# Cross-attention and ternary feed-forward: unrolled per batch, scores as one plain float32 product, z on ScalarE, one engine for the tail

**Profiler page.** One profiled execution on the slowest core, in us unless ns is written; L12 is line 12 of the kernel. 1 busy time (PEld: TensorE's weight loads), 2 busy tenths in 40 slices (PEclk: granted clock), 3 DMA queues, 4 the chain that ended last, 5 costly groups with the idle time before them and its releaser, 6 DMA issues.

```text
span 109.7 us, 2525 instructions
## 1 busy us (share of the span) xinstructions
PE 97.3 (89%) x713; PEld 88.5 (81%) x713; DVE 90.4 (82%) x237; ACT 61.6 (56%) x160; POOL 67.5 (62%) x116
## 2 busy tenths in 40 slices
PE   6969869979969699989998998999999999899940
PEld 6958759969949699869988997979999989878510
DVE  0255996788899999999999999999999888779730
ACT  4013938935640849557693966768593465518220
POOL 4042463856987675878688687957977552207440
PEclk9999999999999999999999999999999999999998
DMA  3999679996135817253737455375604400000775
GB/s 78 276 342 356 170 197 305 229 282 198 68 70 213 261 31 174 106 149 131 197 99 264 129 151 141 139 207 158 195 9 140 126 15 0 0 6 8 236 259 167
DMA packets 6856, 17.23 MB, mean 157 GB/s; under 512 B 976, under 2 KB 1312, under 8 KB 6848
## 3 DMA queue, kind: packets, MB, share of 16 engines
q1 hardware_dynamic: 6848, 17.13, 53.0%
HBM read 15.29 MB, written 1.84 MB: 156 GB/s over the span
## 4 chain that ended last, share of the span: by engine, by line
DVE 35%; PE 29%; issue 17%; POOL 5%; ACT 4%; DMA 3%; DVEq 2%; POOLq 1%; ACTq 0%
PE ps_o_t L428 6%; DVE xn L659 5%; PE ps_att L401 4%; DVE q_t_lo L643 4%; PE ps_scores L368 4%; DMA x_sb<-xr 3%; DVE stats L727 3%; DVE x_sb L763 3%; DVE z L652 3%; DVE stats L668 3%; PE ps_scores L446 3%; DVE neg_max L689 3%; PE ps_q_t L388 2%; DVE xn_t_lo L636 2%; DVE mv L672 2%
## 5 line engine op out<-in xcount | busy, mean ns | idle before, releaser
L298 POOL TENSOR_TENSOR ctx_t_lo<-ctx_t_sb,ctx_t_hi 128x750 fp32r<-128x750 f32 x15 | 24.8, 1650 | 1.7 <-ACT ctx_t_hi L528 1.7
L428 PE MATMUL ps_o_t<-probs_t,ctx_sb 125*128 125x112 f32 x192 | 24.0, 275 | 0.0
L428 PEld LDWEIGHTS ps_o_t<-probs_t,ctx_sb 125*128 125x128 f32 x192 | 22.7, 192 | 0.0
L548 ACT ACTIVATE probs<-ps_scores,neg_max 112x375 f32<-112x375 f32 x16 | 9.2, 574 | 15.3 <-DVE neg_max L689 15.3
L652 DVE TENSOR_SCALAR z<-x_sb,mv,rstd 112x256 f32<-112x256 f32 (+1 forms) x16 | 16.4, 1026 | 1.4 <-issue 1.1
L555 ACT ACTIVATE y_t<-ps_z_t,wvf_sb,gamma_n 128x112 f32 (+1 forms) x31 | 12.3, 456 | 3.5 <-PE ps_z_t L419 2.6
L309 POOL TENSOR_TENSOR ve<-mv,eps 112x1 f32<-112x1 f32 x16 | 3.6, 227 | 16.0 <-DVE mv L672 16.0
L315 POOL TENSOR_TENSOR xbv<-x_sb,bv_all 112x256 f32<-112x256 f32 x16 | 13.3, 834 | 0.0
L528 ACT CAST ctx_t_hi<-ctx_t_sb 128x750 fp32r<-128x750 f32 x16 | 13.3, 829 | 0.0
L659 DVE TENSOR_SCALAR xn<-x_sb,mv,rstd 112x256 f32<-112x256 f32 (+1 forms) x16 | 12.3, 769 | 1.1 <-POOL rstd L311 1.0
L541 ACT ACTIVATE q_t_hi<-ps_q_t,qk_b 128x224 fp32r<-128x224 f32 x15 | 5.9, 444 | 9.2 <-PE ps_q_t L388 9.2
(11 more groups left out here) (142 smaller groups left out, 235.6 us busy)
## 6 DMA issues: line engine op xcount, KB each, us to landing
ctx_t_sb<-ctx_t SPq DMA_DIRECT2D x16, 375.0 KB, 3.2
ctx_sb<-ctx SPq DMA_DIRECT2D x16, 336.0 KB
out<-out_sb SPq DMA_DIRECT2D x7, 224.0 KB, 2.7
x_sb<-xr SPq DMA_DIRECT2D x2, 448.0 KB, 7.4
x_sb<-xr SPq DMA_DIRECT2D x1, 672.0 KB, 7.3
ctx_sb<-ctx SPq DMA_DIRECT2D x16, 39.0 KB
wvf_sb<-wvf SPq DMA_DIRECT2D x1, 514.0 KB, 8.1
wqk_sb<-wqk SPq DMA_DIRECT2D x1, 513.0 KB, 4.4
```

Of the source, the lines that this page charges most:

```text
L298: nc.gpsimd.tensor_tensor(ctx_t_lo[:, par, :, 0:SK], ctx_t_sb[:, par, :].rearrange("p (k t) -> p k t", k=KD), ctx_t_hi[:, par, :, 0:SK].bi ...
L428: last = nc.tensor.matmul(ps_o_t[:, m * SQ:(m + 1) * SQ], ctx_sb[:, par, j, m * P:(m + 1) * P], probs_t[:, par, j, :], start=(j == 0), sto ...
L548: nc.scalar.activation(probs[:, other, :], ps_scores[other][0:SQ, 0:SK], ACT.Exp, bias=neg_max[:, other:other + 1], accum_out=row_sum[:, o ...
```

**Starting point.**

- Time, median of 3 runs: 112.23 us (112.2 to 112.67)
- Profiled execution, its own time: 111.47 us
- Its span in the profile: 109.7 us
- Granted TensorE clock, mean: 0.997
- Busy: TensorE (matmul) / VectorE / GpSimd / ScalarE: 97.3 / 90.4 / 67.5 / 61.6 us
- VectorE busy from 30 to 80 us: 9.73, 9.77, 9.77, 9.77, 9.86 of each 10 us
- TensorE busy in the same stretches: 8.11, 9.29, 9.56, 9.54, 9.95 of each 10 us
- First scores matmul / last of the maximum's matmuls / last final add begins: 13.4 / 97.73 / 105.40 us

**Task.**

```python
xn = layernorm(x)                                   # over 256
q = xn @ Wq.T + bq;  k = ctx @ Wk.T + bk;  v = ctx @ Wv.T + bv
x1 = x + softmax(q @ k.T) @ v                       # no scaling of the scores
y = layernorm(x1) * gamma + beta
s = max(abs(y over ALL batches)) / 127;  yq = round(y / s) * s
mask = abs(W) > 0.7 * mean(abs(W));  Wq3 = alpha * sign(W) * mask
out = x1 + yq @ Wq3.T
```

**Modification.**

- Every loop is written out per batch; the schedule of each engine is a static list, without hardware loops.
- The scores are 2 plain float32 matmuls of 375 columns (q_t and ctx_t as they are) where there were 6 fp32r ones of 376. ctx_t_hi, ctx_t_lo and q_t_lo are gone, with the casts on ScalarE and the subtractions on GpSimd and VectorE that made them.
- q is projected for 2, 2, 4, 4 and 4 batches at a time; the first two groups are plain float32 products too.
- ctx_t is held in 5 buffers and ctx in 4 (before 2 and 2). x comes in 5 parts instead of 4, wqk in two halves, wv and wf apart.
- z of batches 0 to 12 is made on ScalarE, from a shift that VectorE makes (112x1); VectorE makes z of 13, 14 and 15. The affine step and the maximum of y take two batches at a time, except for the last two. GpSimd keeps the roots (two batches at a time for the first normalisation), the sum with bv and the low part of qk; the small adds of eps go to VectorE.
- In the tail VectorE rounds 2 pieces and ScalarE 7, and VectorE does all 9 final adds; GpSimd has no part in it. The last piece is one batch instead of two. The offset is taken off by products with w_q itself instead of its column sum. The matmuls without use that stood between the last ticks and before the tail are gone.

```diff
+    GROUPS = [(0, 2), (2, 4), (4, 8), (8, 12), (12, 16)]
+    SLOT = 4 * SQ
+    PLAIN = 2
+    RT, RC = 5, 4
+    X_PARTS = [(0, 2), (2, 4), (4, 8), (8, 12), (12, 16)]
+
+    UNITS = [(0, 2), (2, 4), (4, 6), (6, 8), (8, 10), (10, 12), (12, 14), (14, 15), (15, 16)]
+    Z_ON_DVE = 13
+
+    PIECES = [(0, 1)] + [(b, b + 2) for b in range(1, B - 1, 2)] + [(B - 1, B)]
+    ROUND_BY = {"dve": (0, 1), "act": (2, 3, 4, 5, 6, 7, 8)}
+    EARLY = 4
...
+            load_wqk(0)
+            load_wqk(1)
+            load_ctx_t(0)
...
-            def low_ctx_t(b, par):
-                if have(b, 0, B - 1):
-                    at_least(pool, ctx_t_hi_ready, b + 1)
-                    if isinstance(b, int) and b == 1:
-                        pool.wait_ge(ctx_t_lo_ready, 1)
-                    nc.gpsimd.tensor_tensor(ctx_t_lo[:, par, :, 0:SK], ctx_t_sb[:, par, :].rearrange("p (k t) -> p k t", k=KD),
-                                            ctx_t_hi[:, par, :, 0:SK].bitcast(F32), ALU.subtract).then_inc(ctx_t_lo_ready, 1)
...
-            def scores(t, other):
-                if have(t + 1, 0, B - 1):
-                    at_least(pe, ctx_t_lo_ready, t + 2)
-                    at_least(pe, probs_ready, t)
-                    for i, (q, c) in enumerate(((q_t_hi, ctx_t_hi), (q_t_hi, ctx_t_lo), (q_t_lo, ctx_t_hi))):
-                        for k in range(KD):
-                            if i != 1:
-                                at_least(pe, q_t_hi_ready if i == 0 else q_t_lo_ready, t + 1 - other + 1 + k)
-                            last = nc.tensor.matmul(ps_scores[other][0:SQ, 0:SKE], q[:, k, other, :], c[:, other, k, :],
-                                                    start=(i == 0 and k == 0), stop=(i == 2 and k == KD - 1))
-                    last.then_inc(scores_ready, 1)
...
+            def project(g, m):
+                lo, hi = GROUPS[g]
+                n = (hi - lo) * SQ
+
+                if m == 0:
+                    at_least(pe, q_ready, 2 * g)
+                elif g >= 3:
+                    pe.wait_ge(q_ready, 2 * g + 1)
+                if g < PLAIN:
+                    pe.wait_ge(xn_t_f_ready, g + 1)
+                    for k in range(KD):
+                        pe.wait_ge(qk_f_ready[k], 1)
+                        last = nc.tensor.matmul(q_bank(g, m)[:, 0:n], qk_f[:, k, m * P:(m + 1) * P], xn_t_f[:, g, k, :],
+                                                start=(k == 0), stop=(k == KD - 1))
+                    last.then_inc(q_in_psum, 1)
+                    return
+                pe.wait_ge(xn_t_lo_ready, hi // 2 - PLAIN)
+                if (g, m) == (len(GROUPS) - 1, 0):
+                    pe.wait_ge(w_delta_ready, 1)
+                if (g, m) == (PLAIN, 0):
+                    pe.wait_ge(qk_lo_ready, KD)
+                for i, (w, xt) in enumerate(((qk_hi, xn_t_hi), (qk_hi, xn_t_lo), (qk_lo, xn_t_hi))):
+                    for k in range(KD):
+                        last = nc.tensor.matmul(q_bank(g, m)[:, 0:n], w[:, k, m * P:(m + 1) * P], xt[:, g % 2, k, 0:n],
+                                                start=(i == 0 and k == 0), stop=(i == 2 and k == KD - 1))
+                last.then_inc(q_in_psum, 1)
+
...
+            def scores(b):
+                if b >= B:
+                    return
+                at_least(pe, probs_ready, b - 1)
+                pe.wait_ge(ctx_t_in[b % RT], 16 * (b // RT + 1))
+                g = group(b)
+                for k in range(KD):
+                    pe.wait_ge(q_ready, 2 * g + k + 1)
+                    last = nc.tensor.matmul(ps_sc[b % 2][0:SQ, 0:SK], q_t[:, g % 2, k, q_cols(b)],
+                                            ctx_t_sb[:, b % RT, k * SK:(k + 1) * SK], start=(k == 0), stop=(k == KD - 1))
+                last.then_inc(scores_ready, 1)
+
...
+            def take_off_offset(n):
+                lo, hi = PIECES[n]
+                for k in range(KD):
+                    for b in range(hi - lo):
+                        nc.tensor.matmul(ps_tail[n][0:SQ, b * D:(b + 1) * D], minus_offset[:, :], w_q[:, k, :],
+                                         start=(k == 0 and b == 0), stop=False, skip_group_check=True)
...
+            for t in range(4, B):
+                scores(t + 1)
+                if t in PROJECT_AT:
+                    project(*PROJECT_AT[t])
+                transpose_probs(t)
+                attend(t - 1)
+                if t in XN_AT:
+                    transpose_xn(XN_AT[t])
+                if t < B - 1:
+                    transpose_z(t - 2)
+                context_of(t)
+                if t == 8:
...
-            for t in range(LOOP_END + 1, B):
-                tick(t, t % 2)
-            keep_warm(ps_scores[0], 2)
-            tick(B, 0)
-            keep_warm(ps_scores[0], 3)
-            tick(B + 1, 1)
-            keep_warm(ps_scores[0], 6)
-            tick(B + 2, 0)
...
+            def take_q(g, m):
+                lo, hi = GROUPS[g]
+                n = (hi - lo) * SQ
+                act.wait_ge(q_in_psum, 2 * g + m + 1)
+                if g >= 2:
+
+                    act.wait_ge(scores_ready, GROUPS[g - 2][1])
+                nc.scalar.activation(q_t[:, g % 2, m, 0:n], q_bank(g, m)[:, 0:n], ACT.Identity, bias=qk_b[:, m:m + 1]).then_inc(q_ready, 1)
...
+            def normalise(b):
+                if not 0 <= b < Z_ON_DVE:
+                    return
+                act.wait_ge(shift2_ready, b + 1)
+                at_least(act, z_in_psum, b - 1)
+                nc.scalar.activation(z[:, b % 2, :], x1_sb[:, b, :], ACT.Identity, bias=shift2[:, b:b + 1],
+                                     scale=rstd2[:, b:b + 1]).then_inc(z_ready, 1)
...
+                lo, hi = UNITS[u]
+                act.wait_ge(z_in_psum, hi)
+                n = (hi - lo) * SQ
+                for k in range(KD if hi < B else 1):
+                    last = nc.scalar.activation(y_t[:, k, lo * SQ:hi * SQ], ps_z[:, k * n:(k + 1) * n], ACT.Identity,
                                                 bias=beta[:, k:k + 1], scale=gamma_n[:, k:k + 1])
...
+            def shift(b):
+
+                if not 0 <= b < Z_ON_DVE:
+                    return
+                dve.wait_ge(rstd2_ready, b + 1)
+                nc.vector.tensor_scalar(shift2[:, b:b + 1], mv2[:, b, 0:1], rstd2[:, b:b + 1], -1.0,
+                                        ALU.mult, ALU.mult).then_inc(shift2_ready, 1)
...
+            STATS_AT = {5: (12,), 6: (13,), 7: (14, 15)}
+            XN_AT = {4: 5, 7: 6, 8: 7}
+            WEIGHT_AT = {9: (weight_count,), 10: (weight_sum,), 11: (weight_signs,), 13: (weight_scale,)}
+            MAX_AT = {5: (0,), 6: (1,), 8: (2,), 10: (3,), 12: (4,), 14: (5,)}
+            for t in range(4, B):
+                shift(t - 2)
+                low_o(t - 1)
+                normalise(t - 2)
+                if t == 9:
+                    weight_threshold()
+                if t in XN_AT:
+                    normalise_x(XN_AT[t])
+                negative_max(t + 1)
+                row_reciprocal(t)
+                residual(t - 1)
+                x1_aggregate(t - 1)
+                for b in STATS_AT.get(t, ()):
+                    x_stats(b)
+                    x_aggregate(b)
+                if t in XN_AT:
+                    low_xn(XN_AT[t])
+                for u in MAX_AT.get(t, ()):
+                    largest(u)
+                for step in WEIGHT_AT.get(t, ()):
+                    step()
...
+            low_o(B - 1)
+            normalise(B - 2)
+            residual(B - 1)
+            x1_aggregate(B - 1)
+            largest(len(UNITS) - 3)
+            largest(len(UNITS) - 2)
+            normalise(B - 1)
...
-            for n in ROUND_BY["dve"]:
+            def round_piece(n):
                 cols = slice(PIECES[n][0] * SQ, PIECES[n][1] * SQ)
                 nc.vector.tensor_scalar(y_r[:, :, cols], y_t[:, :, cols], act_inv[:, :], ROUND, ALU.mult, ALU.add)\
                   .then_inc(rounded["dve"], 1)
-                if n == 0:
-                    nc.vector.tensor_tensor(out_scale[:, :], act_scale[:, :], w_alpha[:, :], ALU.mult).then_inc(out_scale_ready, 1)
-            dve.wait_ge(out_scale_ready, 1)
-            for n in FINISH_BY["dve"]:
+
+            def finish(n):
                 lo, hi = PIECES[n]
                 dve.wait_ge(ffn_in_psum, n + 1)
...
+            round_piece(0)
+            nc.vector.tensor_tensor(out_scale[:, :], act_scale[:, :], w_alpha[:, :], ALU.mult).then_inc(out_scale_ready, 1)
+            round_piece(1)
+            dve.wait_ge(out_scale_ready, 1)
+            for n in range(len(PIECES)):
+                finish(n)
```

(267 more changed lines are left out.)

813 lines of the change are left out of this document (281 added, 532 removed).

**Forecast.** VectorE was to fall to some 4 us a batch, leaving TensorE as the bound; savings of 1.7 + 1.5 + 0.5 + 0.3 = 4.0 us were to turn 112.2 into 108.2 us, range 104.8 to 112.0.

**Outcome.** Run time went up by 1.7%.

| | before | after |
|---|---|---|
| Median of 20 runs | 111.61 us (110.12 to 113.73) | 113.50 us (112.06 to 114.78) |
| Ratio, 95% interval | | 1.0168 (1.0129 to 1.0207): slower |
| Profiled execution, time / span | 111.47 / 109.7 us | 112.81 / 110.8 us |
| Busy: TensorE / VectorE / GpSimd / ScalarE | 97.3 / 90.4 / 67.5 / 61.6 us | 96.7 / 73.5 / 28.8 / 53.5 us |
| Mean granted clock of the profiled execution | 0.997 | 0.984 |

Ratios compare the fast executions of each kernel alone (those within about 1.5% of its fastest), and medians take all of them, so a ratio can differ from the quotient of the medians, by up to 1.1% here.

A forecast was written before the change was run, and what follows sets the result against it.

The forecast's parts named there:

- the pace of the loop: In the loop over batches, a batch was to fall from 4.76 to 4.65 us, saving 15 x 0.11 = 1.7 us.
- the case for slower: Float32 scores cost 1.5 us or more, TensorE needs 4.9 us a batch, static-order waits add: 113.5 us; slower 0.11.
- wider projections: In the loop, wider q groups were to give back 0.1 us a batch on TensorE.
- Scores: Two float32 score matmuls on TensorE: 1.3 us estimated, at most 1.5, against about 1.1 before, +0.2 us a batch.
- The steady part: In the loop over batches, each batch was to get 0.11 us shorter, at 4.65 us.
- The start: Before the first scores, the splitting of ctx_t and q goes: 1.5 us saved.
- Tail, store and the useless matmuls: At the end, the tail about even, the store 0.5 us earlier, dropped matmuls without use 0.3 us saved.

**Why the prediction was wrong.**

**What was measured.** The time was forecast at 108.2 us from 112.2, in a range of 104.8 to 112.0 and faster with a chance of 0.83, and came out 1.7% slower: 113.5 us beside 111.6.

**The main cause.** The pipeline's fill. From the first to the fourth context product the changed kernel takes 21.78 us, the kernel before 15.14. In the rewritten lists of VectorE, GpSimd and ScalarE, work for batches 4 to 9 stands ahead of small steps for which TensorE waits now (the low part of o and of xn, the high part of o). TensorE waits 1.91, 1.24 and 0.64 us, and the granted clock falls to 0.60 of full speed in the mean from 28 to 32 us. Moving six entries of those lists, with loads and arithmetic untouched, took the ratio to the kernel before from 1.017 to 0.986: 3.1%, 3.4 us, more than the whole loss of 1.9. In the profiles that stretch went from 21.78 to 18.51 us. The fallen clock is a part of that cause: with the lists as they were and useless matmuls in the two longest waits, the kernel came out 1.2 us faster than the change.

**The step of the prediction that failed** is the one that took the pace of the loop, 4.76 us a batch before and 4.65 after, for all 15 intervals. Measured from the first to the last context product it was 5.04 us in the mean after the change (75.57 us in all): 4.48 in the last twelve intervals and 7.26 in the first three. The prediction had asked whether each engine has less work than a batch takes, which was so, and not in what order the first batches ask for it. The static order was named only in the case for slower, as something on top of dearer scores, and without a price. It was the other way round: the scores were no dearer than forecast, and three batches lost 6.6 us, of which mending the order alone gave back 3.3. The 4.65 has no working of its own either: 4.76 with the prediction's + 0.2 for scores and - 0.1 for wider projections is 4.86.

**Terms that held.**
- Scores: 1.3 us estimated from a 112-column product, 1.28 measured.
- The steady part: 12 batches fell from 56.27 to 53.79 us, 0.21 us a batch, where 0.11 was forecast. TensorE's idle time there fell from 2.76 to 1.08 us. The projection for batches 6 and 7, 1.33 us before, now stands with that for 4 and 5 between the first and the fourth context product; without this shift the gain is about (2.48 - 1.33) / 12 = 0.10 us a batch, an estimate. That it meets the 0.11 is partly luck, as that figure was not worked out.
- VectorE fell from over 97% busy to 70 to 81% of each 10 us from 40 to 80 us (7.02, 8.06, 7.57, 7.36), and TensorE became the bound (9.48 to 10.00 us of each 10).
- The start: 1.5 us forecast, 2.18 measured to the first context product. It varies: in four profiled kernels with the loads of the change this product starts at 16.04 to 16.81 us.
- Tail, store and the useless matmuls: 0.8 us forecast, 0.88 measured from the last context product on. With all nine final adds, VectorE's last one begins 6.3 us after the reciprocal of the scale begins (100.55 to 106.88); before it was 6.6 (98.80 to 105.40).

**With the stall mostly removed** the direction of the forecast holds and somewhat over half of its size: the kernel with the lists reordered and x of batches 4 to 7 loaded early and taken into the statistics early took 108.92 us beside 111.50, 2.1% less, where 3.6% was forecast. In that kernel the first to the fourth context product still takes 17.03 us against 15.14. Some 1.2 us of that is the projection that moved forward: one for four batches stands in that stretch (27.87 to 30.38 us), where there was one for two (26.38 to 27.71). With the lists reordered and the loads left as they were the stretch takes 18.51 us; the rest of the loss was not taken apart.

**What was not the cause.** Loading x of batches 4 to 7 before the context of batch 1, with nothing else, gained nothing (114.42 us, ratio 1.023, interval 1.013 to 1.033, against 1.017): VectorE came to its statistics no sooner, since it stood 3.5 us before the low part of wv. Whether the early load helps once the order is right stays open (0.979 against 0.986, intervals overlapping). Dearer scores were not the cause either: at some 0.2 us a batch they are 0.6 of the 6.6 us.

**What to carry to other kernels.**

Relieving an engine pays only where its list lets the freed time be used: when a loop is written out by hand, go through its first batches instruction by instruction, and put the small step that the bounding engine waits for ahead of all work for later batches. Cut the span at one marker per batch and compare the parts: here three parts of four were faster by 5.5 us together, and one of three batches lost 6.6. Note what work moved across a cut before taking a difference for a gain. When one stall is mended and the time hardly moves, look for the next wait in the same stretch before giving the theory up.

**What the runs showed of the hardware.**

- Waits of about 1 to 2 us, of TensorE, were followed by half clock in some executions and not in others. In the changed kernel it was waits of 1.91 and 1.24 us with 0.5 us of work between them, and the context product behind them, 1.50 us elsewhere, took 2.77. A wait of 2.07 us before the same product was followed by half clock (2.77 us again) with three of the list entries moved, and by full clock (1.50 us, granted clock 1.00) with all six moved. So the length of one wait does not decide it, and these runs do not show what does. In the changed kernel the mean clock was 0.957 to 0.984 in 20 executions, median 0.967; in the kernel before it was 0.949 to 1.000 in 29, median 0.991, and with useless matmuls in the waits 0.987 to 1.000 in 12, median 0.992. So how far the clock falls goes with the schedule, and one profile is not enough to see it.
- A `tensor_scalar` of 112x256 on VectorE (z) took 1.03 us in the mean before the change. One by one it took 0.40 or 0.41 us in the four cases with no GpSimd instruction beside it. In the ten that began during a GpSimd subtraction of 128x750 it took 0.65 to 1.75 us, and each ended 0.14 to 0.16 us after that subtraction, however early it had begun:

```profile
68.72 1.66 POOL L298 TENSOR_TENSOR ctx_t_lo<-ctx_t_sb,ctx_t_hi 128x750 fp32r<-128x750 f32 x1
68.79 1.75 DVE L652 TENSOR_SCALAR z<-x_sb,mv,rstd 112x256 f32<-112x256 f32 x1
```

  After the change, with GpSimd at 26% of the span, the same operation has a median of 0.41 us, and 0.72 at most:

```profile
L710 DVE TENSOR_SCALAR z<-x_sb,mv,rstd x3: 404/412/718, 91.9 to 97.5; 112x256 f32<-112x256 f32 x3
```

  So much of what z cost VectorE before was not z. On ScalarE it takes 0.60 us.
- Two float32 matmuls of 375 columns take 1.28 us, six fp32r ones of 376 about 1.1 us: about 3.5 times as long per matmul. The Trainium skill, page "FP8 and Floating Point Precision", section "TensorE Precision Notes", gives true float32 as four passes through the array; the trace roughly agrees (0.64 us against 0.17 to 0.20 for one matmul by the starts of the score matmuls before the change, 3.1 to 3.8 times).
